# Metaformer layer on one core: the scan's first slice split into two half slices that are stored separately, the scan's loops written out

### What is the reference?

```python
x = x + convlstm(_ln_c(x), W_is, b_is, W_ss, b_ss)     # along H, kernel 3 in W, output to the left and centre only
t = _to_tokens(x)                                       # (B, H*W, C)
Wx = einsum('bti,hi->bth', _ln_t(t), W)
Wx = batch_norm(Wx, gamma, beta)                        # over all B*H*W tokens
def step(yt, wx_t):
    yt = sigmoid(wx_t + yt @ V.T)
    return yt, yt
ys = scan(step, zeros, Wx)                              # over the H*W tokens, in order
x = from_tokens(t + ys)
```

### What was edited?

Slice 0, in DRAM (`out` and `wx_scratch`) and in its SBUF slot, is laid out as two half slices of four columns each: `[half][row][4 columns x 16]` in place of `[row][8 columns x 16]`. Its accumulating store becomes two, one for each half as soon as its four columns are done. In the rows stage, the store of a row to `out` becomes two transfers (slice 0, and the others), as does the store of the first half of `Wx`; the counts that are waited for follow. `x1_scratch` keeps its layout. The loops over the slices on TensorE, ScalarE and VectorE, which took the slot's address from a register, are written out with constant addresses. The exact serial scan, left out below, and the host's reordering of the output follow the new layout.

```diff
...
@@ -45,6 +45,7 @@
 HALF = PAIRS * GB
 SW = 8
 SLICES = W // SW
+HALF_SW = SW // 2
 SC = B * SW
 RING, FIRST_KEPT = 3, 5
 SLOT = H * SC
...
@@ -208,10 +212,21 @@
         def q_columns(q):
             return (Q_FIRST[q + 1] - Q_FIRST[q]) * B
-        def columns(at, q, w):
-
-            rows = Q_FIRST[q + 1] - Q_FIRST[q]
-            return slices[:, bass.ds(at + Q_FIRST[q] * SC, rows * SC)].rearrange("c (h n) -> c h n", h=rows)[:, :, w * B:(w + 1) * B]
+        def columns(ws, q, w):
+
+            at, n = slot_of(ws) * SLOT, SC
+            if ws == 0:
+                at, n, w = at + w // HALF_SW * (SLOT // 2), SC // 2, w % HALF_SW
+            rows = slices[:, at + Q_FIRST[q] * n:at + Q_FIRST[q + 1] * n].rearrange("c (h n) -> c h n", n=n)
+            return rows[:, :, w * B:(w + 1) * B]
+
+        def halves_of_first(d):
+
+            return d[:, 0, :, :].rearrange("c h n -> c (h n)").rearrange("c (a h n) -> c a h n", a=2, h=H)
+
+        def one_row(d, first, last, row):
+
+            return d[:, first:last, row:row + 1, :].rearrange("c s r n -> c s (r n)")
         def by_row(tile):
             return tile.rearrange("c (h b) -> c h b", b=B)
...
@@ -246,9 +261,12 @@
             def store_wx(r, half):
                 sp.wait_ge(ev_done, r.count(2, half + 1))
                 src = stage[half].rearrange("c (s n) -> c s n", n=SC)
-                first = half * SLICES // 2
-                sp.dma_start(wx_d[:, first:first + SLICES // 2, bass.ds(r.count(1), 1), :].rearrange("c s r n -> c s (r n)"),
-                             src).then_inc(wx_out[half], 16)
+                first, row = half * SLICES // 2, r.count(1)
+                if half == 0:
+                    sp.dma_start(halves_of_first(wx_d)[:, :, row, :],
+                                 src[:, 0, :].rearrange("c (a n) -> c a n", a=2)).then_inc(wx_out[0], 16)
+                skip = 1 - half
+                sp.dma_start(one_row(wx_d, first + skip, first + SLICES // 2, row), src[:, skip:, :]).then_inc(wx_out[half], 16)
                 if half:
                     kept = slices[:, :].rearrange("c (k h n) -> c k h n", k=2 * RING, h=H)
                     for a, b in ((FIRST_KEPT, FIRST_KEPT + 1), (FIRST_KEPT + 1, SLICES)):
...
@@ -272,9 +290,13 @@
                              ).then_inc(bc_in[ln], 16)
             def load_slice(ws, first, last, done):
-                a = slot_of(ws) * SLOT
-                sp.dma_start(slices[:, a + first * SC:a + last * SC],
-                             wx_d[:, ws, first:last, :].rearrange("c h n -> c (h n)")).then_inc(done, 16)
+                own = slices[:, slot_of(ws) * SLOT:(slot_of(ws) + 1) * SLOT]
+                if ws == 0:
+                    dst = own.rearrange("c (a h n) -> c a h n", a=2, h=H)[:, :, first:last, :]
+                    src = halves_of_first(wx_d)[:, :, first:last, :]
+                    sp.dma_start(dst.rearrange("c a h n -> c a (h n)"), src.rearrange("c a h n -> c a (h n)")).then_inc(done, 16)
+                else:
+                    sp.dma_start(own, wx_d[:, ws, :, :].rearrange("c h n -> c (h n)")).then_inc(done, 16)
             load_xt(Row(0, 0), 0)
...
@@ -284,12 +306,14 @@
                 if tokens:
                     r1 = r + -1
                     sp.wait_ge(x1_done, r1.count(2, 2))
-                    src = x1[r1.p].rearrange("c (s n) -> c s n", s=SLICES)
-                    for dst in (out_d, x1_d):
-                        sp.dma_start(dst[:, :, bass.ds(r1.count(1), 1), :].rearrange("c s r n -> c s (r n)"),
-                                     src).then_inc(x1_out[r1.p], 16)
+                    src, row = x1[r1.p].rearrange("c (s n) -> c s n", s=SLICES), r1.count(1)
+                    for dst, part in ((one_row(out_d, 1, SLICES, row), src[:, 1:, :]),
+                                      (halves_of_first(out_d)[:, :, row, :],
+                                       x1[r1.p][:, 0:SC].rearrange("c (a n) -> c a n", a=2)),
+                                      (one_row(x1_d, 0, SLICES, row), src)):
+                        sp.dma_start(dst, part).then_inc(x1_out[r1.p], 16)
                 if t == H + 1:
-                    sp.wait_ge(wx_out[0], 16 * (H - 2))
+                    sp.wait_ge(wx_out[0], 32 * (H - 2))
                     load_slice(0, 0, H - 2, early_in)
                 if late:
                     store_wx(r + -3, 0)
...
@@ -305,32 +329,36 @@
             rows(sp, row)
-            sp.wait_ge(wx_out[0], 16 * H)
+            sp.wait_ge(wx_out[0], 32 * H)
             sp.wait_ge(wx_out[1], 48 * H)
             for p in range(2):
-                sp.wait_ge(x1_out[p], 32 * H // 2)
+                sp.wait_ge(x1_out[p], 48 * H // 2)
             sp.wait_ge(bn_done, 2 * H)
             sp.wait_ge(early_in, 16)
             for ws in range(FIRST_KEPT):
                 if ws:
                     sp.wait_ge(slice_in, 16 * ws)
                 if ws >= RING:
-                    sp.wait_ge(slice_out[ws - RING], 16)
+                    sp.wait_ge(slice_out[ws - RING], 32 if ws == RING else 16)
                     for q in range(Q):
                         sp.wait_ge(vy_done[q], WARM + (ws - RING + 1) * SW)
                 load_slice(ws, 0 if ws else H - 2, H, slice_in)
             for ws in range(SLICES):
-                sp.wait_ge(slice_out[ws], 16)
+                sp.wait_ge(slice_out[ws], 16 if ws else 32)
...
@@ -453,14 +481,12 @@
             for w in range(1, SW):
                 for q in range(Q):
                     pe.wait_ge(y_done[q], WARM + w)
-                    vy(q, columns(slot_of(0) * SLOT, q, w - 1), WARM + w)
-            with pe.Fori(1, SLICES) as ws:
-                here = pe.snap(slot_of(ws) * SLOT)
-                before = pe.snap(slot_of(ws + -1) * SLOT)
+                    vy(q, columns(0, q, w - 1), WARM + w)
+            for ws in range(1, SLICES):
                 for w in range(SW):
                     for q in range(Q):
                         pe.wait_ge(y_done[q], ws * SW + (WARM + w))
-                        vy(q, columns(here, q, w - 1) if w else columns(before, q, SW - 1), None)
+                        vy(q, columns(ws, q, w - 1) if w else columns(ws - 1, q, SW - 1), None)
             pe.wait_ge(cmp_step, 3)
             nc.tensor.matmul(p_ps[:, 0:1], ones_f, same, start=True, stop=True).then_inc(cmp_sum, 1)
             pe.wait_ge(flag_ready, 1)
...
@@ -614,12 +640,11 @@
                     act.wait_ge(z_done[q], j)
                     y = warm_columns(warm_y[j % 2], q)
                     nc.scalar.activation(y, z_ps[q][:, 0:y.shape[1]], ACT.Sigmoid, bias=bn_b).then_inc(y_done[q], 1)
-            with act.Fori(0, SLICES) as ws:
-                here = act.snap(slot_of(ws) * SLOT)
+            for ws in range(SLICES):
                 for w in range(SW):
                     for q in range(Q):
                         act.wait_ge(z_done[q], ws * SW + (WARM + w))
-                        nc.scalar.activation(columns(here, q, w), by_row(z_ps[q][:, 0:q_columns(q)]), ACT.Sigmoid,
+                        nc.scalar.activation(columns(ws, q, w), by_row(z_ps[q][:, 0:q_columns(q)]), ACT.Sigmoid,
                                              bias=bn_b).then_inc(y_done[q], 1)
             act.wait_ge(flag_ready, 1)
             f = act.value_load(flag[0:1, 0:1])
...
@@ -697,17 +722,24 @@
             for p in range(2):
-                pool.wait_ge(x1_out[p], 32 * H // 2)
-            for ws in range(SLICES):
+                pool.wait_ge(x1_out[p], 48 * H // 2)
+            def add_to_output(dst, src, done):
+                pool.dma_start(dst.rearrange("c h n -> c (h n)"), src, accum_op=ALU.add, max_dma_last_dim=2048).then_inc(done, 16)
+
+            for a in range(2):
+                for q in range(Q):
+                    pool.wait_ge(y_done[q], WARM + (a + 1) * HALF_SW)
+                at = slot_of(0) * SLOT + a * SLOT // 2
+                add_to_output(halves_of_first(out_d)[:, a, :, :], slices[:, at:at + SLOT // 2], slice_out[0])
+            for ws in range(1, SLICES):
                 for q in range(Q):
                     pool.wait_ge(y_done[q], WARM + (ws + 1) * SW)
                 if ws == RING - 1:
                     pool.wait_ge(slice_in, 16 * FIRST_KEPT)
                 s = slot_of(ws)
-                pool.dma_start(out_d[:, ws, :, :].rearrange("c h n -> c (h n)"), slices[:, s * SLOT:(s + 1) * SLOT],
-                               accum_op=ALU.add, max_dma_last_dim=2048).then_inc(slice_out[ws], 16)
+                add_to_output(out_d[:, ws, :, :], slices[:, s * SLOT:(s + 1) * SLOT], slice_out[ws])
             for ws in range(SLICES):
-                pool.wait_ge(slice_out[ws], 16)
+                pool.wait_ge(slice_out[ws], 16 if ws else 32)
         @block.vector
...
@@ -881,15 +913,13 @@
                 for q in range(Q):
                     dve.wait_ge(vy_done[q], j)
                     z(q, warm_source(j, q))
```

(42 more changed lines are left out.)

### What does the profiler show before the change?

How to read it: one execution, slowest core, us unless ns; L and a number is a source line. 1 busy time by engine, 2 the same in 40 slices (tenths; PEclk the granted TensorE clock), 3 DMA queues, 4 the chain that set the end, 5 groups by cost and what they waited for, 6 DMA issues and landing times.

```text
span 1799.7 us, 38244 instructions
## 1 busy us (share of the span) xinstructions
PE 1628.5 (90%) x13820; PEld 1414.9 (79%) x13820; DVE 1233.5 (69%) x4010; ACT 1288.3 (72%) x2242; POOL 1303.6 (72%) x595
## 2 busy tenths in 40 slices
PE   0799999999999999999999999999999998397760
PEld 0688888888888888888888888888888887285650
DVE  5577777777777777777777777777777766496760
ACT  1677777777777777777777777777777777296650
POOL 2788888888888888888888888888888886200100
PEclk9999999999999999999999999999999999598885
DMA  3456666666666666666666666666666654759999
GB/s 126 153 198 209 208 218 221 220 221 217 213 210 212 211 213 219 221 221 210 198 224 204 212 218 220 221 221 217 211 211 211 212 177 127 271 160 260 213 208 197
DMA packets 318270, 373.98 MB, mean 208 GB/s; under 512 B 46480, under 2 KB 268048, under 8 KB 301072
## 3 DMA queue, kind: packets, MB, share of 16 engines
q1 hardware_dynamic: 300432, 336.69, 55.2%
q0 software_dynamic: 16512, 33.55, 10.3%
q10 hardware_dynamic: 1152, 1.45, 0.2%
HBM read 223.75 MB, written 135.32 MB: 200 GB/s over the span
## 4 chain that ended last, share of the span: by engine, by line
PE 86%; DMA 5%; DVE 3%; POOL 1%; issue 1%; ACT 1%; ACTq 0%; DVEq 0%; POOLq 0%; SPq 0%
PE gate_ps L386 55%; PE s_ps L364 18%; PE q_ps L411 5%; PE gate_ps L444 4%; PE p_ps L399 3%; DMA out<-slices 2%; PE p_ps L444 1%; DMA wx_scratch<-slices 1%; DMA slices<-wx_scratch 1%; DVE gate_ps L878 1%; DMA slices<-stats_scratch 1%; POOL slices L649 1%; DMA slices<-w_ss 0%; ACT slices L622 0%; POOL slices L656 0%
## 5 line engine op out<-in xcount | busy, mean ns | idle before, releaser
L386 PE MATMUL gate_ps<-slices 128*128 128x256 f16 x9120 | 1112.7, 273 | 5.0 <-ACT gate_ps L567 5.0
L386 PEld LDWEIGHTS gate_ps<-slices 128*128 128x128 f16 x9120 | 893.9, 98 | 135.8 <-ACT gate_ps L567 6.8
L364 PE MATMUL s_ps<-slices 128*128 128x256 f16 x3048 | 418.3, 273 | 43.7 <-POOL slices L684 43.7
L654 POOL TENSOR_TENSOR slices<-slices 128x1024 f32<-128x1024 f32 x128 | 301.8, 2358 | 131.0 <-DMA slices<-stats_scratch 131.0
L578 ACT ACTIVATE gate_ps<-gate_ps,extra 128x512 f32<-128x512 f32 x384 | 287.5, 749 | 130.9 <-PE gate_ps L386 130.9
L364 PEld LDWEIGHTS s_ps<-slices 128*128 128x128 f16 x3048 | 299.4, 98 | 79.7 <-issue 44.5
L656 POOL TENSOR_TENSOR slices<-slices 128x1024 f32<-128x1024 f32 x128 | 302.1, 2360 | 10.0
L567 ACT COPY gate_ps<-s_ps 128x512 f32<-128x512 f32 x512 | 287.8, 562 | 4.0 <-PE s_ps L364 3.9
L649 POOL TENSOR_TENSOR slices<-slices 128x16 f32<-128x16 f32 x67 | 194.6, 2904 | 98.7 <-DVE slices L788 91.9
L804 DVE TENSOR_TENSOR gate_ps<-gate_ps,extra 128x512 f32<-128x512 f32 x128 | 89.6, 700 | 155.4 <-ACT gate_ps L578 155.4
L799 DVE TENSOR_TENSOR extra<-gate_ps,extra 128x512 f32<-128x512 f32 x128 | 88.6, 692 | 122.6 <-ACT gate_ps L578 122.5
(11 more groups left out here) (90 smaller groups left out, 1921.2 us busy)
## 6 DMA issues: line engine op xcount, KB each, us to landing
slices<-stats_scratch SPq DMA_DIRECT2D x128, 1024.0 KB, 5.3
slices<-xt SPq DMA_DIRECT2D x64, 512.0 KB, 7.6
slices<-x SPq DMA_DIRECT2D x64, 512.0 KB, 3.7
out<-slices SPq DMA_DIRECT2D x64, 512.0 KB, 4.9
x_scratch<-slices SPq DMA_DIRECT2D x64, 512.0 KB, 5.8
wx_scratch<-slices SPq DMA_DIRECT2D x128, 256.0 KB, 4.6
out<-slices POOLq DMA_DIRECT2D x8, 4096.0 KB, 45.4
slices<-wx_scratch SPq DMA_DIRECT2D x4, 4096.0 KB, 13.0
```

The source lines that it names most:

```text
L364: last = nc.tensor.matmul(s_ps[k % 2][:, 0:HALF].rearrange("c (j b) -> c j b", b=GB), w, v, start=(n == 0), stop=(n == len(parts) - 1))
L386: last = nc.tensor.matmul(pairs(gate_ps[k][:, :], q), w, v, start=False, stop=(n == len(steps) - 1), skip_group_check=True)
L654: nc.gpsimd.tensor_tensor(normed[ln], shape(src), shape(bc[ln][:, 1, :]), ALU.subtract).then_inc(centred[ln], 1)
```

### What were the times without the change?

| what | value |
|---|---|
| time, median of 3 (lowest to highest) | 1802.55 us (1801.60 to 1802.81) |
| profiled execution: its time, its span | 1801.56 us, 1799.7 us |
| busy PE / DVE / ACT / POOL | 1628.5 / 1233.5 / 1288.3 / 1303.6 us |
| DMA packets, bytes | 318270, 373.98 MB (mean 208 GB/s) |
| chain of work that ended last | PE 86%, DMA 5%, DVE 3% of the span |
| `out<-slices` by GpSimd, 8 of 4096 KB: median from issue to landing | 45.4 us |
| `slices<-wx_scratch`, 4 of 4096 KB: median from issue to landing | 13.0 us |

### What was expected?

The prediction took TensorE to bound the gates and the DMA engines everything from the scan's first stored slice on. Its terms, -7.6 - 1.5 + 0.6 = -8.5 us, gave 1794 us, between 1790 and 1799.5.

### Faster or slower?

Change in run time: -0.41%.

The kernel takes 1794.70 us after the change (median of 6 runs, 1793.80 to 1795.22), against 1802.06 us before (6 runs). The ratio is 0.9959, 95% interval 0.9947 to 0.9972: 7.4 us less. The profiled execution has a span of 1792.8 us, 6.9 us less than before.

What follows compares the result with a forecast made beforehand.

Steps and rivals of the forecast that it cites:

- What bounds the kernel: Whole kernel: TensorE while the gates run, the DMA engines from the scan's first stored slice on, with hardly a gap.
- The first half keeps the queue fed until the second is stored: Scan, slice 0: each half store transfers for 10.1 us, longer than the 7.6 us to the next half.
- The tail of six stores behind the second load keeps its length: End of the scan: six stores, 121.6 us at 207 GB/s, fill the 127.9 us to the end, unchanged.
- The sum: Whole kernel: -7.6 - 1.5 + 0.6 = -8.5 us, giving 1794 us.
- 7.6 us for half a slice: Scan, slice 0: storing after four of eight columns starts the queue 7.6 us earlier, while the DMA engines were idle.
- 1.5 us for the loops: Scan, slice boundaries: written-out loops ready the second half and slice 1 1 to 2 us sooner, closing a gap; counted -1.5.
- took off 0.6 us: Scan: one more store to issue and smaller pieces at the hand-over cost 0.6 us.
- The loops: Scan: writing them out drops overhead at slice boundaries, 1 to 2 us, closing the gap when store 0 lands early.
- The two more transfers in each row: Rows stage: two more, smaller DMA transfers a row are issued, expected to hide behind TensorE.
- the strongest way to a slower kernel that the prediction named: Rows stage: issues delay statistics and TensorE 0.2 us in each of 64 rows, 12.8 us, 1807 us; slower 0.07.

### Why was the prediction right, and which of its terms were off?

**The main cause.** The first accumulating store is issued 7.84 us earlier (1603.67 to 1595.83 us), into a stretch in which the DMA engines stood idle (0 GB/s before, 127 GB/s after, between 1596 and 1604 us), and everything up to the end of the span is a queue of transfers that is nearly full from there on: eight slices stored at 207 GB/s and two loads of 12.2 us are 186 of the 196 us that it lasts. From the issue of the first store to the end of the span are 196.0 us before the change, 196.1 us with only the loops written out, 195.9 us with both half stores held back until slice 0 is whole, and 197.0 us with the change; only where the queue runs short at the hand-over to slice 1 is it longer, 198.0 us with the loops kept and 199.5 us with quarters in place of halves (loops written out). With the half stores held back, all else of the change in place, the kernel took 1801.34 us; with the early half store and the loops kept from slice 1 on, 1796.56 us; with the early half store and all loops written out, 1794.70 us; the kernel before took 1802.06 us.

**What bounds the kernel: right.** The prediction held that from the first store on the DMA engines set the time, with hardly a gap. The runs bear it out: writing the loops out, and nothing else, made slice 1's store ready 3.3 us earlier and the end only 1.1 us, the amount by which the first store moved. The largest hole stands behind the landing of the second load, where 87 GB/s move between 1664 and 1672 us; the kernel before has it too (103 GB/s between 1672 and 1680 us), so it takes nothing from the gain.

**The first half keeps the queue fed until the second is stored: right.** After the change the DMA engines move 204 GB/s between 1604 and 1616 us, while the second half is computed and stored.

**The tail of six stores behind the second load keeps its length: right within 0.5 us.** From the landing of the second load to the end are 127.9 us before (1799.7 - 1671.82) and 128.4 us after (1792.8 - 1664.40).

**The sum: right in direction and near in size, but the gain was counted about 1 us too large.** It added 7.6 us for half a slice, taken from the old 15.2 us of eight columns, and 1.5 us for the loops, 9.1 us together, and took off 0.6 us. From slice 0's first activation to the first store are 15.22 us before (1603.67 - 1588.45) and 7.62 us after (1595.83 - 1588.21): these 7.6 us hold both, for eight written-out columns take 13.85 us, so that half of them is 6.9 us, and the other 0.7 us are what writing them out gave. The 1.5 us stood for a gap at the hand-over to slice 1 that the faster columns close; closing it keeps a loss away, but adds nothing to the earlier start. Three smaller terms complete the measured sum. The warm-up columns ahead of slice 0 took 22.50 us in place of 23.02, which the prediction did not count; over the six traces they take 22.09 to 23.02 us, and 22.99 in a kernel that differs from the changed one only in when the half stores are issued, so these 0.5 us may be the scatter of single executions. The scan began 0.28 us later (1565.43 to 1565.71). And 0.94 us were lost behind the first store, where 0.6 us had been allowed: 7.60 + 0.52 - 0.28 - 0.94 = 6.90 us, the difference of the spans.

**The loops: half right.** The prediction gave them the closing of a gap at the hand-over, which shows: with the loops kept from slice 1 on, slice 1's store comes 1.1 us later, the DMA engines fall to 155 GB/s between 1616 and 1624 us, and the median time is 1.9 us longer, though the ranges of the runs touch. It put their overhead at the slice boundaries; the traces show it in every column: 1.82 us a column inside slice 0 and 1.90 us inside slice 1 before, 1.73 us after. Alone the written-out loops brought 1.0 us, which is not clear of noise.

**The two more transfers in each row: hidden, as forecast.** TensorE's idle time ahead of its largest group went from 5.0 to 5.4 us in the whole span; the strongest way to a slower kernel that the prediction named, 0.2 us of delay in each of the 64 rows, did not come. The new pieces are 256 B each. The Trainium skill, "DMA: Bandwidth & Descriptors", section "Specifications", says that transfers need at least 512 B for line rate. The trace after agrees: in the rows stage a packet of 256 B took 18.1 ns on average and one of 512 B 27.0 ns, so two small ones take a third longer than one of twice the size. The traces also show that this costs next to nothing where TensorE sets the pace: packets under 512 B went from 46480 to 81312, and the scan began at 1565.40 to 1566.71 us in the four kernels with the split row transfers, against 1565.43 and 1565.91 us in the two without.

**How far the step goes.** With four quarters the first store came 3.3 us earlier still (1592.52), and the time fell by 0.6 us only (1794.09), which is not clear of noise. The queue had run dry by the time slice 1's store was issued (1616.63): the DMA engines moved 37 GB/s between 1616 and 1617 us and 14 GB/s in the microsecond behind it. Slice 1's store lands 34.9 us after that issue; its own bytes and slice 3's load, which runs beside it, are 32.5 us of them. So the early store pays until the next slice's computing sets the pace; halves are near that point.

### What carries over to other kernels?

When a stretch ends in a queue of transfers that never runs dry, the time of its end is the time at which the queue starts plus its bytes: make the first piece ready sooner, not the later ones. Cut the first piece so that each part's transfer lasts longer than the computing of the next part, and look at the first hand-over, where a queue that starts early can run dry; there faster computing of the second piece begins to count. Do not add the gain of an earlier start to the gain of faster computing ahead of it: the second shrinks the first. Nor count the closing of a gap as a gain when the gap would only have opened through the change itself.

### What did the hardware show beside this?

After the change, the store of the last slice was issued at 1731.46 us, and the trace gives the landing of an earlier store as what ended GpSimd's idle time before it, 18.43 us long. The program asks for no such wait there; the store of slice 4 landed at 1731.12 us. Before the change all stores of the tail followed the activations, and slice 4's store had landed (1738.04 us) ahead of the last issue (1739.86 us). That a queue takes only so many stores in flight is the likely reason, but this was not tried. It cost nothing here, since the DMA engines moved 208 GB/s throughout that stretch.
